# Message stage of a graph network: bias of the second layer as a 128-row float32r product, transposed attributes copied by ScalarE

## The chip, the cores and the metric

The kernel runs on one core of a Trainium2 chip. The metric is device microseconds of one execution. Every number on the kernel before comes from its timed runs or from one profiled execution.

## The reference

Two graph layers stand behind each other: graph attention over 12,500 nodes and 200,000 edges (two attention layers), and then a gated message layer, which is the one that the change touches:

```python
edge_index = jnp.stack([src, dst])
h = jnp.maximum(_layernorm(x), 0.0)
# the message layer; rbf is edge_attr_64, [200000, 64]; h is [12500, 256]
gate = jax.nn.sigmoid(jax.nn.silu(rbf @ W1 + b1) @ W2 + b2)
msg = gate * h[src]
aggr = jax.ops.segment_sum(msg, dst, num_segments=h.shape[0])
upd = jax.nn.silu(jnp.concatenate([h, aggr], axis=-1) @ U1 + c1) @ U2 + c2
x = x + h + upd
```

All is float32. W1 is 64 x 256, W2 is 256 x 256, b2 has 256 numbers.

## The kernel before

The kernel is a chain of stages, each a block in which every engine has its own program: constants, sorting, the tables of visits, twice project and attend, renew, then `pass_messages` (the stage of the change), then `finish_nodes`. Edges are sorted by destination and handled in blocks of 128. A *visit* is one block of 128 edges against one tile of 128 nodes. Four visits make a *turn* (`q` in the code); four turns make a step of 16 visits, with two buffers (`p`). The stage has 417 turns or so.

What the engines do in `pass_messages`, in the order of their programs in turn `q` of the loop:

- **TensorE (PE)**, lines 1461 to 1471. It transposes the attributes of turn q+2 into `psX` (L1419, four products of 128 x 128 with the identity, in float32r), makes the first half of layer two of turn q+1 (`second`, L1440 and L1442), sums two weighted visits by destination (`sums`, L1450), makes layer one of turn q+2 (`first`, L1428, four float32r products of 512 columns), then the second half of layer two (L1440, L1442) and the other two sums. In each half of layer two there are two outputs of 128 edges x 256; each begins with the bias (L1440: ones in three rows times three bfloat16 parts of b2 in three rows) and goes on with two float32 products (L1442). A float32 product appears in the trace as two weight loads and two matmuls, so a bias is followed by four matmuls of L1442. A float32r or bfloat16 product is one load and one matmul.
- **VectorE (DVE)**, lines 1564 to 1586. It copies the transposed attributes from `psX` to `rbfT` (L1526, `turn`), multiplies gathered rows by the gate (L1534, `weigh`), builds the one-hot matrix for the sums (L1543), adds two sums from PSUM to the accumulator (L1552, `add`), splits the attributes of turn q+3 into a leading and a rest half (L1303 to L1305, `halve`), weighs the other half of the visits and adds the other two sums. Each step of four turns begins with `dve.load`, which reads 16 registers.
- **ScalarE (ACT)**, lines 1486 to 1496. Tanh on the first half of layer two (L1483, `gates`), SiLU on layer one of the next turn (L1478, twice), Tanh on the second half.
- **GpSimd (POOL)**, L1400, issues one gather of 128 rows of `h` per visit; **SyncE (SP)**, L1371 to L1376, issues index, node and attribute loads of a step two steps ahead.

The order is written out by hand. Engines wait for each other by counting semaphores: PE's `first` waits for `rbfT_up`, counted by the copy of L1526; `halve` waits for `turned`, counted by the transposes, and PE's transposes wait for `halves_up`, counted by `halve`.

Ahead of the loop, `split_bias` (L1286) makes the three bfloat16 parts of b2 on VectorE, and the accumulator is cleared (L1503).

Of the kernel before, what the change touches and what calls it, by code (L numbers as in the profile page):

```python
# [13 lines left out]
P = 128  # L14
F = 256
# [14 lines left out]
F32R = mybir.dt.float32r  # L30
# [81 lines left out]
def constants(nc, K):  # L112

    with ExitStack() as ctx:
        sb, ps, sem = allocators(nc, ctx, "constants")
        col_i, row_i, head_i, fill = (sb(n, s, I32) for n, s in
                                ((("col_i", [P, P])), ("row_i", [P, 1]), ("head_i", [H, R]), ("fill", [R, 2])))
        iotas, linked = sem("iotas"), sem("dve_linked")
        block = phase_block(nc, ctx, sem)

        @block.gpsimd
        def _(pool):
            pool.iota(col_i[:, :], [[1, P]], base=0, channel_multiplier=0).then_inc(iotas, 1)
            pool.iota(row_i[:, :], [[0, 1]], base=0, channel_multiplier=1).then_inc(iotas, 1)
            pool.iota(head_i[:, :], [[0, U], [1, H]], base=0, channel_multiplier=0).then_inc(iotas, 1)

        @block.vector
        def _(dve):
            link = Linked(dve, linked)
            dve.wait_ge(iotas, 3)  # L130
            link.run(dve.tensor_copy(K.col[:, :], col_i[:, :]))
            link.run(dve.tensor_copy(K.row[:, :], row_i[:, :]))
            link.run(dve.tensor_scalar(K.ident[:, :], K.col[:, :], K.row[:, 0:1], None, ALU.is_equal))
            dve.tensor_copy(K.ident_r[:, :], K.ident[:, :])

            link.run(dve.tensor_scalar(fill[:, 0:1], row_i[0:R, :], H - 1, None, ALU.bitwise_and))
            link.run(dve.tensor_scalar(fill[:, 1:2], row_i[0:R, :], H.bit_length() - 1, None,
                                       ALU.logical_shift_right))
            link.run(dve.tensor_copy(K.hu[:, :], fill[:, :]))
            link.run(dve.tensor_scalar(K.head_of[:, :], K.col[0:R, 0:H], K.hu[:, 0:1], None, ALU.is_equal))  # L140
            link.run(dve.tensor_scalar(K.visit_of[:, :], K.col[0:R, 0:U], K.hu[:, 1:2], None, ALU.is_equal))
            link.run(dve.tensor_copy(K.rows_of[:, :], head_i[:, :]))
            link.run(dve.tensor_scalar(K.rows_of[:, :], K.rows_of[:, :], K.row[0:H, 0:1], None, ALU.is_equal))
            link.run(dve.memset(K.ones[:, :], 1.0))
            link.run(dve.memset(K.every[:, :], 1.0))
            link.run(dve.memset(K.ones3[:, :], 1.0))
            link.run(dve.tensor_copy(K.col3[:, :], K.ident[0:3, 0:3]))
            link.run(dve.memset(K.eps[:, :], EPS))


def pad_edges(nc, S, K, M, src, dst):
# [1157 lines left out]
        ins.then_inc(done, 1)  # L1309


def pass_messages(nc, S, K, M, attr, W1_d, b1_d, W2_d, b2_d, acc):


# [4 lines left out]
    with ExitStack() as ctx:  # L1319
# [15 lines left out]
        W1_high = sb("W1_high", [P, F])  # L1335
        W2 = sb("W2", [P, 2, F])
        b1 = sb("b1", [P, 2])
        b2 = sb("b2", [3, F])
        b2_3 = sb("b2_3", [3, F], BF16)
        part = sb("part", [3, F], BF16)  # L1340
        rest = sb("rest", [3, 2, F])
        psX = ps("psX", [P, 512])
        psH = ps("psH", [P, 2, 512])
        psG = ps("psG", [P, 2, 512])
# [11 lines left out]
        @block.sync  # L1356
        def _(sp):
            regs = [sp.alloc_register(f"sp_block{u}") for u in range(U)]
            sp.dma_start(tile_r[:, :], M.tile.rearrange("(o n) -> o n", o=1)).then_inc(lists_up, 16)
            sp.dma_start(block_r[:, :], M.block.rearrange("(o n) -> o n", o=1)).then_inc(lists_up, 16)  # L1360
            for n in range(2):
                sp.dma_start(W1[n * NR:n * NR + NR, :], W1_d).then_inc(weights_up, 16)
            sp.dma_start(W2[:, :, :], W2_d.rearrange("(k p) f -> p k f", p=P)).then_inc(weights_up, 16)
            sp.dma_start(b1[:, :].unsqueeze(2), b1_d.rearrange("(k p o) -> p k o", p=P, o=1), allow_slow_non_contiguous=True)\
                .then_inc(weights_up, 16)
            sp.dma_start(b2[:, :], b2_d.rearrange("(o f) -> o f", o=1).broadcast_to([3, F])).then_inc(weights_up, 16)
            sp.wait_ge(lists_up, 32)
            sp.wait_ge(M.attr_up, S.attr_copies * 16)

            def tables(i, p):  # L1370
                sp.dma_start(index[:, p, :], M.src_col[:, bass.ds(i * U, U)]).then_inc(index_up[p], 16)  # L1371
                sp.dma_start(local_c[:, p, :], M.local_col[:, bass.ds(i * U, U)]).then_inc(tables_up[p], 16)
                sp.load(regs, block_r[0:1, bass.ds(i * U, U)])
                for u in range(U):
                    b = sp.snap(regs[u], min_val=0, max_val=S.EB - 1)
                    sp.dma_start(rbf[:, p, u, :], attr[bass.ds(b * P, P), :]).then_inc(tables_up[p], 16)  # L1376

            tables(0, 0)
            tables(1, 1)
            with sp.Fori(0, NI // 2) as j:  # L1380
                for p in range(2):
                    i = j * 2 + p

                    sp.wait_ge(gathered[p], j * (16 * U) + 16 * U)
                    sp.wait_ge(hot_up, i * (U // Q) + U // Q)
                    sp.wait_ge(halves_up, i * (U // Q) + U // Q)
                    tables(i + 2, p)
            for p in range(2):
                sp.wait_ge(tables_up[p], (NI // 2 + 1) * 16 * (U + 1))
                sp.wait_ge(index_up[p], (NI // 2 + 1) * 16)  # L1390
# [20 lines left out]
        def _(pe):  # L1411
# [20 lines left out]
            def second(q, c, s):  # L1432

                if c == 0:
                    pe.wait_ge(hidden_up, 2 * q + 2)
                pe.wait_ge(gate_up, 2 * q + c + 1)
                for k in range(2):
                    out = psG[:, c, k * F:k * F + F]
                    e = (c * 2 + k) * P
                    pe.matmul(out, K.ones3[:, :], b2_3[:, :], start=True, stop=False)  # L1440
                    for m in range(2):
                        mm = pe.matmul(out, hidden[:, s % 2, m, e:e + P], W2[:, m, :], start=False, stop=(m == 1))  # L1442
                mm.then_inc(gate_in, 1)
# [29 lines left out]
        @block.scalar  # L1473
        def _(act):
            def silus(q, s):
                for m in range(2):
                    act.wait_ge(hidden_in, 2 * q + m + 1)
                    act.activation(hidden[:, s, m, :], psH[:, m, :], ACT.Silu, bias=b1[:, m:m + 1]).then_inc(hidden_up, 1)  # L1478

            def gates(q, c):  # L1480
                act.wait_ge(gate_in, 2 * q + c + 1)
                act.wait_ge(gate_free, 2 * q + c + 1)
                act.activation(gate[:, c, :, :], psG[:, c, :], ACT.Tanh, scale=0.5).then_inc(gate_up, 1)  # L1483

            def quad(q, s):
                gates(q, 0)
                silus(q + 1, 1 - s)
                gates(q, 1)

            act.sem_inc(gate_up, 2)  # L1490
            act.wait_ge(weights_up, 80)
            silus(0, 0)
            with act.Fori(0, NI * (U // Q) // 2) as pair:
                for s in range(2):
                    quad(pair * 2 + s, s)
            quad(NI * (U // Q), 0)

        @block.vector
        def _(dve):
            link = Linked(dve, linked)  # L1500
            dve.wait_ge(weights_up, 80)
            split_bias(dve, link, K, b2_3, b2, part, rest)
            dve.memset(acc[:, :], 0.0).then_inc(added, CREDIT)  # L1503
            dve.sem_inc(gate_free, 2)
            split_exactly(dve, link, W1_part[:, 0, :], W1_part[:, 1, :], W1_high[:, :], W1[:, :])
# [4 lines left out]
            def halve(q, p, s, j):  # L1510
# [7 lines left out]
                own = rbf[:, p, s * Q:s * Q + Q, :]  # L1518
                high, low = (halves[:, s % 2, :, n, :] for n in range(2))
                split_exactly(dve, LoopLinked(dve, halved, q, 1), high, low, leading[:, :, :], own, halves_up)  # L1520

            def turn(q):
                dve.wait_ge(turned, q + 1)
                if not (isinstance(q, int) and q == 0):
                    dve.wait_ge(hidden_in, 2 * q)
                dve.tensor_copy(rbfT[:, :], psX[:, :]).then_inc(rbfT_up, 1)  # L1526

            def weigh(q, c, p, s, j):

# [23 lines left out]

            halve(0, 0, 0, 0)
            halve(1, 0, 1, 0)
            turn(0)
            halve(2, 0, 2, 0)
            turn(1)
            for s in range(U // Q):
                one_hot(0, s)  # L1560
            for c in range(2):
# [2 lines left out]
            with dve.Fori(0, NI // 2) as j:  # L1564
                for p in range(2):
                    i = j * 2 + p
                    dve.load(regs, tile_r[0:1, bass.ds(i * U, U)])
                    for s in range(U // Q):
# [4 lines left out]
                            k = p * (U // Q) + s + ahead  # L1573
                            return k // (U // Q) % 2, k % (U // Q), j + 1 if k >= 2 * (U // Q) else j

                        turn(q + 2)
                        weigh(q + 1, 0, *at(1))
                        if s == 0:
                            dve.wait_ge(tables_up[1 - p], (j + p) * (16 * (U + 1)) + 16 * (U + 1))
                        one_hot(1 - p, s)  # L1580
                        freed(q + 1, 0)
                        add(q, 0, s, regs)
                        halve(q + 3, *at(3))
                        weigh(q + 1, 1, *at(1))
                        freed(q + 1, 1)
                        add(q, 1, s, regs)
# [194 lines left out]
def build(nc, x, src, dst, attr, W1, al1, ar1, W2, al2, ar2, V1, b1, V2, b2, U1, c1, U2, c2, out):  # L1781
    S = Sizes(x.shape[0], src.shape[0])
    M = Memory(nc, S)
    with ExitStack() as ctx:
# [13 lines left out]
        K.eps = sb("eps", [P, 1])  # L1798
        K.every = sb("every", [P, P])
        K.ident_r = sb("ident_r", [P, P], F32R)  # L1800
        K.unsorted = sb("unsorted", [1, 1], I32)
        M.zeros = sb("zeros", [S.EB * P - S.E, NR])
        M.attr_up = sem("attributes_up")
# [40 lines left out]
```

## Time and profile before

| | |
|---|---|
| time, median of 3 runs | 9466.86 us (9459.51 to 9474.33) |
| profiled execution, span | 9460.8 us |
| mean granted clock of TensorE over the span | 0.817 |
| first transpose of the message stage, last one of the loop | 5641.43 us, 9072 us |
| PE busy in the span | 7465.0 us (79%) |
| VectorE, ScalarE, GpSimd busy | 6165.5, 4709.1, 5203.2 us |

The page lists no other time of the profiled execution than its span; it lies within the range of the three runs, 6 us under their median. The shares of the whole span mix the attention stages, in which PE waits and its clock is often at its lower level, with the message stage, in which it is nearly always busy at full clock. For the change only the stretch from 5640 to 9085 us counts.

In the rows, `PE` is a matmul and `PEld` the load of its weights. A matmul's row is some 0.17 us longer than the time in which its columns go through, so rows of back-to-back matmuls overlap; what one costs is read from the distance between starts.

### The profile page before, as it was taken

What the parts mean: (1) busy time and instruction counts of PE and PEld (TensorE: products, weight loads), DVE (VectorE), ACT (ScalarE), POOL (GpSimd) and SP (SyncE); (2) the same over time, 40 slices, a digit from 0 to 9 for tenths busy, and PEclk for the clock granted to TensorE, in tenths of its full rate; (3) what the DMA queues carried; (4) which work ended last, traced back from release to release, by engine and by line L of the source; (5) the groups of instructions that cost most, each with busy time, mean ns of one, the idle gap of its engine ahead of it and who ended that gap; (6) DMA issues with size and microseconds to landing.
All of it is one profiled execution on the core that took longest, in us unless ns stands there. A gap on an engine that the chain in (4) does not pass through costs nothing. (4 is left out here: it accounts for less than half of the span.)

```text
span 9460.8 us, 167081 instructions
## 1 busy us (share of the span) xinstructions
PE 7465.0 (79%) x30590; PEld 5066.4 (54%) x30591; DVE 6165.5 (65%) x17895; ACT 4709.1 (50%) x16247; POOL 5203.2 (55%) x5301
## 2 busy tenths in 40 slices
PE   0557777777765577777777319999999999999989
PEld 0434444444434344444444207777777777777778
DVE  3357777777765677777777776666666666666643
ACT  0347777777762577777777543222322232223222
POOL 1067777777761777777777434444444444444420
PEclk8766666776678677666666559999999999999999
DMA  3235555555552444444444543222332223323233
GB/s 57 98 113 149 147 149 148 150 149 148 149 142 110 118 128 128 130 129 128 128 131 128 157 149 85 80 80 78 82 81 80 79 79 80 82 80 80 79 93 107
DMA packets 752416, 1061.74 MB, mean 112 GB/s; under 512 B 451805, under 2 KB 540939, under 8 KB 750683
## 3 DMA queue, kind: packets, MB, share of 16 engines
q0 software_dynamic: 266736, 753.44, 28.2%
q1 hardware_dynamic: 485562, 307.90, 11.8%
q8 instruction: 10, 0.16, 0.0%
q14 instruction: 28, 0.22, 0.0%
q10 hardware_dynamic: 80, 0.02, 0.0%
HBM read 976.45 MB, written 137.16 MB: 118 GB/s over the span
## 5 line engine op out<-in xcount | busy, mean ns | idle before, releaser
L957 POOL DMA_INDIRECT attend_G<-table,attend_index x3392 | 3392.0, 1000 | 1171.4 <-issue 869.4
L1004 PE MATMUL attend_psP<-attend_G,attend_hot 128*128 128x260 f32 x6656 | 2835.6, 559 | 549.3 <-DVE all_acc L1132 173.3
L1039 ACT ACTIVATE attend_G<-attend_G 128x64 f32<-128x64 f32 x13312 | 3199.9, 334 | 6.8
L1400 POOL DMA_INDIRECT messages_G<-h,messages_index x1696 | 1656.6, 977 | 1828.5 <-PE messages_psP L1450 788.8
L1004 PEld LDWEIGHTS attend_psP<-attend_G,attend_hot 128*128 128x128 f32 x6656 | 1544.7, 263 | 1155.7 <-ACT attend_G L1039 706.1
L1442 PE MATMUL messages_psG<-messages_W,messages_hidden 128*128 128x256 f32 x6672 | 1888.9, 406 | 0.0
L1483 ACT ACTIVATE messages_gate<-messages_psG 128x512 f32<-128x512 f32 x834 | 497.9, 597 | 2063.0 <-PE messages_psG L1442 2063.0
L1136 DVE TENSOR_TENSOR all_acc<-all_acc,attend_psP 128x260 f32 x3120 | 1312.8, 421 | 192.5 <-DVE all_acc L1136 53.0
L1442 PEld LDWEIGHTS messages_psG<-messages_W,messages_hidden 128*128 128x128 f32 x6672 | 1133.7, 190 | 285.2 <-issue 0.7
L1534 DVE SCALAR_TENSOR_TENSOR messages_G<-messages_gate,messages_G 128x512 f32<-128x512 f32 x834 | 579.2, 695 | 857.4 <-ACT messages_gate L1483 842.5
L1552 DVE TENSOR_TENSOR all_acc<-all_acc,messages_psP 128x256 f32 x1664 | 696.5, 419 | 298.2 <-DVE messages_G L1534 177.1
L1450 PE MATMUL messages_psP<-messages_G,messages_hot 128*128 128x256 f32 x3328 | 854.6, 380 | 0.0
L1478 ACT ACTIVATE messages_hidden<-messages_psH,messages_b 128x512 f32<-128x512 f32 x836 | 528.8, 684 | 344.6 <-PE messages_psH L1428 344.6
L1450 PEld LDWEIGHTS messages_psP<-messages_G,messages_hot 128*128 128x128 f32 x3328 | 634.3, 191 | 84.1
L1028 ACT ACTIVATE attend_shrink<-attend_old 1x4 f32<-1x4 f32 x210 | 42.9, 204 | 1257.6 <-DVE attend_diff L1107 1257.6
L1054 DVE TENSOR_TENSOR attend_hot<-all_col,attend_local_c 128x512 f32<-128x512 f32 x840 | 575.3, 685 | 0.0
L1419 PE MATMUL messages_psX<-all_ident_r,messages_halves 128*128 128x128 f32 x1672 | 312.0, 310 | 324.9 <-DVE messages_halves L1305 324.9
L1428 PE MATMUL messages_psH<-messages_rbfT,messages_W_part 128*128 128x512 f32 x1672 | 525.8, 436 | 22.0 <-DVE messages_rbfT L1526 22.0
L976 PE MATMUL attend_psA<-all_ident,attend_G 128*64 128x128 f32 x210 | 82.4, 392 | 514.7 <-DMA attend_G<-table,attend_index 509.9
L1440 PE MATMUL messages_psG<-messages_b,all_ones 3*128 3x256 bf16 x1668 | 464.3, 278 | 1.1 <-ACT messages_hidden L1478 1.1
L1419 PEld LDWEIGHTS messages_psX<-all_ident_r,messages_halves 128*128 128x128 f32 x1672 | 253.5, 192 | 346.1 <-issue 325.0
L1440 PEld LDWEIGHTS messages_psG<-messages_b,all_ones 3*128 3x128 bf16 x1668 | 151.2, 91 | 459.2 <-issue 428.9
(221 smaller groups left out, 7169.7 us busy)
## 6 DMA issues: line engine op xcount, KB each, us to landing
attend_local_b<-local_row SPq DMA_DIRECT2D x212, 512.0 KB
attend_G<-table,attend_index POOLq DMA_INDIRECT x3392
messages_rbf<-attr SPq DMA_DIRECT2D x1696, 32.0 KB
attr<-in_edge_attr_dram SPq DMA_DIRECT2D x104, 480.0 KB, 4.6
messages_G<-h,messages_index POOLq DMA_INDIRECT x1696
table<-project_row POOLq DMA_DIRECT2D x48, 520.0 KB, 3.4
h<-project_h POOLq DMA_DIRECT2D x24, 512.0 KB, 3.2
renew_hin<-h SPq DMA_DIRECT2D x24, 512.0 KB, 3.8
```

What stands on the lines that cost most here:

```text
L957: pool.indirect_dma_start(G[:, p, u, :], None, M.table, bass.IndirectOffsetOnAxis(index[:, p, u:u + 1], 0))\
L1004: pe.matmul(psP[:, u % BANKS, 0:ROW], hot[:, p, u, :], G[:, p, u, :], start=True, stop=True).then_inc(summed, 1)
L1039: ins = act.activation(row, row, ACT.Copy, scale=G[:, p, u, h * HW + D:h * HW + HW])
L1054: dve.tensor_tensor(hot[:, p, part, :], K.col[:, :].unsqueeze(1).broadcast_to([P, U // 4, P]), local_c[:, p, part].unsqueeze(2).broadcast_ ...
L1136: ins = dve.tensor_tensor(s, s, psP[:, u % BANKS, 0:ROW], ALU.add)
L1400: pool.indirect_dma_start(G[:, p, u, :], None, M.h3, bass.IndirectOffsetOnAxis(index[:, p, u:u + 1], 0))\
L1419: mm = pe.matmul(psX[:, k * P:k * P + P], both, K.ident_r[:, :], start=True, stop=True)
L1440: pe.matmul(out, K.ones3[:, :], b2_3[:, :], start=True, stop=False)
L1442: mm = pe.matmul(out, hidden[:, s % 2, m, e:e + P], W2[:, m, :], start=False, stop=(m == 1))
L1450: pe.matmul(psP[:, c, k, :], hot[:, p, s * Q + v, :], G[:, p, s * Q + v, :], start=True, stop=True).then_inc(summed, 1)
L1534: dve.scalar_tensor_tensor(G[:, p, u:u + 2, :], gate[:, c, :, :], 1.0, G[:, p, u:u + 2, :], ALU.add, ALU.mult)\
L1552: dve.tensor_tensor(a, a, psP[:, c, v % 2, :], ALU.add).then_inc(added, 1)
```

## The change

Three edits in the message stage, and what they need:

1. The bias of layer two is no longer ones(3 x 128) times three bfloat16 parts, but ones(128 x 128) times a 128 x 256 matrix, both in float32r. Row 0 of that matrix is the leading half of b2, row 1 the rest, the other 126 rows are zero; `stack_halves` makes it once. b2 is loaded to all 128 partitions.
2. The copy of the transposed attributes from `psX` to `rbfT` moves from VectorE to ScalarE, at the head of its turn.
3. On VectorE the split of the attributes (`halve`) moves from the middle of the turn to its head, where the copy was.

```diff
+            dve.tensor_copy(K.every_r[:, :], K.every[:, :])
...
+def stack_halves(dve, link, K, out, x, high, low):
+
+    link.run(dve.tensor_scalar(high.bitcast(I32)[:, :], x.bitcast(I32)[:, :], -4096, None, ALU.bitwise_and))
+    link.run(dve.tensor_tensor(low[:, :], x[:, :], high[:, :], ALU.subtract))
+    link.run(dve.tensor_scalar(high[:, :], high[:, :], K.ident[:, 0:1], None, ALU.mult))
+    link.run(dve.scalar_tensor_tensor(out[:, :], low[:, :], K.ident[:, 1:2], high[:, :], ALU.mult, ALU.add))
...
-            sp.dma_start(b2[:, :], b2_d.rearrange("(o f) -> o f", o=1).broadcast_to([3, F])).then_inc(weights_up, 16)
+            sp.dma_start(b2[:, :], b2_d.rearrange("(o f) -> o f", o=1).broadcast_to([P, F])).then_inc(weights_up, 16)
...
-                    pe.matmul(out, K.ones3[:, :], b2_3[:, :], start=True, stop=False)
+                    pe.matmul(out, K.every_r[:, :], b2_part[:, :], start=True, stop=False)
...
+            def turn(q):
+                act.wait_ge(turned, q + 1)
+                if not (isinstance(q, int) and q == 0):
+                    act.wait_ge(hidden_in, 2 * q)
+                act.activation(rbfT[:, :], psX[:, :], ACT.Copy).then_inc(rbfT_up, 1)
+
             def quad(q, s):
+                turn(q + 1)
                 gates(q, 0)
...
+            turn(0)
             silus(0, 0)
...
-            split_bias(dve, link, K, b2_3, b2, part, rest)
+            stack_halves(dve, link, K, b2_part, b2, b2_high, b2_low)
...
-            def turn(q):
-                dve.wait_ge(turned, q + 1)
-                if not (isinstance(q, int) and q == 0):
-                    dve.wait_ge(hidden_in, 2 * q)
-                dve.tensor_copy(rbfT[:, :], psX[:, :]).then_inc(rbfT_up, 1)
-
...
-                        turn(q + 2)
+                        halve(q + 3, *at(3))
                         weigh(q + 1, 0, *at(1))
...
                         add(q, 0, s, regs)
-                        halve(q + 3, *at(3))
                         weigh(q + 1, 1, *at(1))
```

On VectorE, in the second turn of the loop's body, the program before has the copy first, and the split behind the first two additions:

```order
L1526 CAST messages_rbfT<-messages_psX 128x512
L1533 REGISTER_ALU
L1534 SCALAR_TENSOR_TENSOR messages_G<-messages_gate,messages_G 128x512
L1543 TENSOR_TENSOR messages_hot<-all_col,messages_local_c 128x512
...
L1552 TENSOR_TENSOR all_acc<-all_acc,messages_psP 128x256
L1303 TENSOR_SCALAR messages_leading<-messages_rbf 128x256
...
L1304 CAST messages_halves<-messages_leading 128x4x64
L1305 TENSOR_TENSOR messages_halves<-messages_rbf,messages_leading 128x4x64
L1533 REGISTER_ALU
L1534 SCALAR_TENSOR_TENSOR messages_G<-messages_gate,messages_G 128x512
```

The same turn now (lines are some ten further down: L1545 is `weigh`, L1554 the one-hot matrix, L1563 the addition):

```order
L1304 TENSOR_SCALAR messages_leading<-messages_rbf 128x256
L60 REGISTER_ALU
L1305 CAST messages_halves<-messages_leading 128x4x64
L1306 TENSOR_TENSOR messages_halves<-messages_rbf,messages_leading 128x4x64
L1544 ISA
L1545 SCALAR_TENSOR_TENSOR messages_G<-messages_gate,messages_G 128x512
L1554 TENSOR_TENSOR messages_hot<-all_col,messages_local_c 128x512
```

The copy is gone from this engine, and the split stands ahead of the first `weigh` instead of the second one.

On ScalarE, the second turn of the loop's body, before:

```order
L1483 ACTIVATE messages_gate<-messages_psG 128x512 x2
L1477 ISA
L1478 ACTIVATE messages_hidden<-messages_psH,messages_b 128x512
L1477 REGISTER_ALU
L1478 ACTIVATE messages_hidden<-messages_psH,messages_b 128x512
L1483 ACTIVATE messages_gate<-messages_psG 128x512
```

And now (L1492 is `gates`, L1487 `silus`, L1498 the copy):

```order
L1492 ACTIVATE messages_gate<-messages_psG 128x512
L1495 REGISTER_ALU
L1497 REGISTER_ALU
L1498 ACTIVATE messages_rbfT<-messages_psX 128x512
L1492 ACTIVATE messages_gate<-messages_psG 128x512
L1486 REGISTER_ALU
L1487 ACTIVATE messages_hidden<-messages_psH,messages_b 128x512
```

The copy stands between the last Tanh of one turn and the first Tanh of the next. PE's order is unchanged: each bias product stands where it stood, and reads other operands.

## Rows read from the trace of the kernel before

**Rows 1.** Page, the span in 40 slices: granted clock of TensorE, in tenths

```profile
PEclk8766666776678677666666559999999999999999
```

**Rows 2.** Windows: us, busy PE, PEld, DVE, ACT, POOL, clock, DMA, GB/s

```profile
7000.00:7500.00 500.00, 497.27 (x2189) 361.29 (x2188) 312.28 (x670) 149.60 (x244) 233.20 (x244) 1.00 0.30 80
```

**Rows 3.** Waits from 6000 to 9000 us: total us, times, longest

```profile
DVE messages_G L1534 <- ACT messages_gate L1483: 738.2, 635, 1.6
...
PEld messages_psG L1440 <- issue: 374.9, 1095, 0.4
...
PE messages_psH L1428 <- DVE messages_rbfT L1526: 17.5, 45, 0.4
```

**Rows 4.** Timeline of PE: start, us; transposes and layer one of some turns

```profile
7006.82 0.74 PE L1419 MATMUL messages_psX<-all_ident_r,messages_halves 128*128 128x128 f32 x4
...
7044.03 1.19 PE L1428 MATMUL messages_psH<-messages_rbfT,messages_W_part 128*128 128x512 f32 x4 [0.39 <-DVE messages_rbfT L1526]
...
7064.53 0.75 PE L1419 MATMUL messages_psX<-all_ident_r,messages_halves 128*128 128x128 f32 x4
...
7072.65 0.74 PE L1419 MATMUL messages_psX<-all_ident_r,messages_halves 128*128 128x128 f32 x4
```

**Rows 5.** Timeline of PE in narrow windows, single matmuls around biases

```profile
7004.66 0.38 PE L1442 MATMUL messages_psG<-messages_W,messages_hidden 128*128 128x256 f32 x1
7004.97 0.28 PE L1440 MATMUL messages_psG<-messages_b,all_ones 3*128 3x256 bf16 x1
...
7005.50 0.38 PE L1442 MATMUL messages_psG<-messages_W,messages_hidden 128*128 128x256 f32 x1
...
7006.15 0.38 PE L1450 MATMUL messages_psP<-messages_G,messages_hot 128*128 128x256 f32 x1
...
7006.79 0.38 PE L1450 MATMUL messages_psP<-messages_G,messages_hot 128*128 128x256 f32 x1
...
7007.29 0.27 PE L1419 MATMUL messages_psX<-all_ident_r,messages_halves 128*128 128x128 f32 x1
...
7008.02 0.38 PE L1442 MATMUL messages_psG<-messages_W,messages_hidden 128*128 128x256 f32 x1
```

**Rows 6.** Timeline of the weight loads, same stretch

```profile
7004.97 0.09 PEld L1440 LDWEIGHTS messages_psG<-messages_b,all_ones 3*128 3x128 bf16 x1 [0.33 <-issue]
7005.18 0.73 PEld L1442 LDWEIGHTS messages_psG<-messages_W,messages_hidden 128*128 128x128 f32 x4
7005.93 0.84 PEld L1450 LDWEIGHTS messages_psP<-messages_G,messages_hot 128*128 128x128 f32 x4
7006.79 0.63 PEld L1419 LDWEIGHTS messages_psX<-all_ident_r,messages_halves 128*128 128x128 f32 x4
```

**Rows 7.** Timeline of the weight loads in the attention stage

```profile
4003.95 0.50 PEld L1004 LDWEIGHTS attend_psP<-attend_G,attend_hot 128*128 128x128 f32 x2
4004.55 0.15 PEld L982 LDWEIGHTS attend_psE<-all_er,attend_hotT 128*128 128x128 bf16 x1
...
4009.85 0.28 PEld L990 LDWEIGHTS attend_psA<-attend_around,all_rows_of 4*64 4x64 f32 x2 [0.66 <-issue]
```

**Rows 8.** Timeline of PE in narrow windows: float32r matmuls in pairs

```profile
7002.91 0.62 PE L1428 MATMUL messages_psH<-messages_rbfT,messages_W_part 128*128 128x512 f32 x2
...
7007.18 0.39 PE L1419 MATMUL messages_psX<-all_ident_r,messages_halves 128*128 128x128 f32 x2
```

**Rows 9.** Source lines L503, L1428 and L1440: ns minimum, median, maximum

```profile
L503 ACT ACTIVATE visits_local_t<-visits_turned x4: 379/597/598, 169.3 to 171.6; 128x512 f32<-128x512 f32 x3, 128x256 f32<-128x256 f32 x1
...
L1428 PEld LDWEIGHTS messages_psH<-messages_rbfT,messages_W_part x1672: 186/188/338, 5643.3 to 9076.5; 128*128 128x128 f32 x186
...
L1440 PEld LDWEIGHTS messages_psG<-messages_b,all_ones x1668: 89/91/101, 5647.2 to 9078.3; 3*128 3x128 bf16 x186
```

**Rows 10.** Timeline of ScalarE in the finish stage

```profile
9200.29 0.41 ACT L1701 ACTIVATE finish_agg<-all_acc 128x256 f32 x1
9203.27 0.63 ACT L1713 ACTIVATE finish_act<-finish_psH,finish_c 128x128 f32<-128x128 f32 x2 [2.56 <-PE finish_psH L1664]
```

**Rows 11.** Timeline of VectorE around a turn, and a late copy

```profile
7015.24 0.69 DVE L1534 SCALAR_TENSOR_TENSOR messages_G<-messages_gate,messages_G 128x512 f32<-128x512 f32 x1 [1.41 <-ACT messages_gate L1483]
7016.35 0.98 DVE L1552 TENSOR_TENSOR all_acc<-all_acc,messages_psP 128x256 f32 x2 [0.42 <-DVE messages_G L1534]
...
7043.20 0.69 DVE L1526 CAST messages_rbfT<-messages_psX 128x512 fp32r<-128x512 f32 x1 [1.47 <-issue]
```

**Rows 12.** Timeline of VectorE: `split_bias` ahead of the loop, first and last of 11

```profile
5608.35 0.28 DVE L1288 CAST messages_part<-messages_b 3x256 bf16<-3x256 f32 x1 [15.90 <-DMA messages_b<-in_L_gnn_b_dram]
...
5612.14 0.41 DVE L1295 TENSOR_TENSOR messages_b<-messages_b,messages_rest 3x256 bf16<-3x256 bf16 x1
```

More of the change, by code:

```diff
@@ L1337, in pass_messages @@
         b1 = sb("b1", [P, 2])
[L1338 to L1341, printed above, removed]
+        b2 = sb("b2", [P, F])
+        b2_high = sb("b2_high", [P, F])
+        b2_low = sb("b2_low", [P, F])
+        b2_part = sb("b2_part", [P, F], F32R)
         psX = ps("psX", [P, 512])
@@ L1555, in _ @@
             halve(1, 0, 1, 0)
-            turn(0)
             halve(2, 0, 2, 0)
-            turn(1)
             for s in range(U // Q):
@@ L1800, in build @@
         K.ident_r = sb("ident_r", [P, P], F32R)
+        K.every_r = sb("every_r", [P, P], F32R)
         K.unsorted = sb("unsorted", [1, 1], I32)
```

## The prediction

> **What bounds the kernel now.** I read the slices first, to find the stretch of the message stage. Its right-hand part, from about 5650 us on, has the clock at 9 throughout, that is 0.9 or more of the higher level of 2.4 GHz [rows 1]. In one window of it PE is busy for 497 of 500 us at clock 1.00, while VectorE is busy for 312, ScalarE for 150 and GpSimd for 233, and DMA for 0.30 of its time [rows 2]. So PE sets the pace, and only two things can shorten the stage: less time in PE's own stream, or fewer waits of PE. The list of waits gives both [rows 3]. PE waited for VectorE's copy of the attributes in 45 places, 17.5 us in all; and the weight load of the bias was held back 1095 times for 374.9 us by nothing that the profile names. A busy share of 99% doesn't show this second thing, since a matmul's row is longer than its columns take and covers the hole.
>
> The length of a turn is the distance between two transposes. Eight turns run from 7006.82 to 7072.65, 65.83 us or 8.23 each; an undisturbed one, 7064.53 to 7072.65, takes 8.12 [rows 4].
>
> **The bias product, the large term.** What a bias costs is read from single matmuls [rows 5]. From 7005.50 to 7006.15 three matmuls of 256 columns start, so one takes 0.215 us. From the last L1442 ahead of a bias (7004.66) to the second one behind it (7005.50) pass 0.84 us. Two matmuls would be 0.43, so the bias takes 0.41. The loads say why [rows 6]. Loads of L1442, L1450 and L1419, all of 128 rows, follow each other with no idle mark: each is made while the matmul before it runs. The bias's load, of 3 rows, stands idle for 0.33 and starts at 7004.97, 0.31 behind the start of the matmul ahead of it, where 0.215 would do: 0.10 of waiting. The next L1442's load starts only at 7005.18, when the bias is through, and its own duration is exposed as well.
>
> Two things differ between the bias and its neighbours: 3 rows instead of 128, and bfloat16 instead of float32. The attention stage tells them apart [rows 7]. There a bfloat16 load of all 128 rows (L982) follows the float32 loads with no idle mark, and a float32 load of 4 rows (L990) stands idle for 0.66. So the number of rows holds a load back, not the format, and the new bias has 128 rows.
>
> The Trainium skill states the opposite for loads: in "TensorE: Matmul & The Clock Gate", Part 3, a weight load overlaps running matmuls only where its row group differs from theirs. By that rule the loads of 128 rows should be the ones that wait, and the trace does not agree (no idle mark on L1450 at 7005.93 behind L1442). If it held for the new bias, the outcome would be that of the rival "both loads held" below.
>
> What will the new bias take? Two float32r matmuls in a row [rows 8] give, after the duration of one (0.39 of 512 columns, 0.27 of 128) is taken off the pair, 0.23 us for 512 columns and 0.12 for 128. The first halved is 0.115 for 256 columns. The second is what a load takes while the matmul is short, and it also bounds the time in which the next L1442's weights come in behind the bias. Both say 0.11 to 0.12. I take 0.11, as the estimate of a bias with both its loads hidden: a gain of 0.30. From below it can't be under the 0.11 of its columns. From above, if nothing is hidden, it is today's 0.41 with the recorded load of 128 rows (188 ns) in place of that of 3 rows (91 ns) [rows 9]: 0.51, a loss of 0.10.
>
> A turn has four biases. Two stand between blocks of L1442 and one behind layer one: 0.30 each. The fourth stands behind the transposes: from the last L1419 (7007.29) to the second L1442 (7008.02) pass 0.73, and 0.11 + 0.11 + 0.215 = 0.43 would do, again 0.30. But a transpose's row begins a little early (the first stands at 7006.82 [rows 4], only 0.03 behind an L1450 that needs 0.215 [rows 5]), so I count 0.26. Together 3 x 0.30 + 0.26 = 1.16 us a turn. With 1668 biases [rows 9] there are 417 turns: 484 us.
>
> **The copy on ScalarE.** The late copies stand at the heads of steps: L1526 at 7043.20 comes after 1.47 of VectorE's own issue time (the load of 16 registers, and the loop's branch) [rows 11], and layer one then waits [rows 4]. Over eight turns the stalls are 65.83 - 8 x 8.13 = 0.79 us; 417/8 x 0.79 = 41 us. On ScalarE the copy stands behind the Tanh of the half before, which ends some 0.65 behind that half's last matmul. The two sums (4 x 0.215) and the transposes (4 x 0.11) take 1.3 us after it, so ScalarE is free when the transposes end. A copy of 512 columns from PSUM took 597 ns there [rows 9]. Layer one comes 1.95 (half of layer two) + 0.86 (sums) = 2.8 us after the transposes, so 0.6 of copy and its signals are hidden with 2 us to spare, and the stall is gone in every turn. I take the whole 41. Bounds: nothing, if another wait of the same size takes its place, and 41. Queued behind the copy on ScalarE is the Tanh that waits for a half finished 1.95 us after the transposes: it is not delayed. A reload of function tables would cost more, but Copy and SiLU alternate on ScalarE in the finish stage with no table load between them [rows 10].
>
> **The split at the head of VectorE's turn.** It moves three instructions, no DMA, 1.1 us ahead. Behind it now stand the first weigh of the turn, the one-hot matrix and the first additions. Their users are far off: the weighed rows go into sums of the next turn, and the accumulator's PSUM is written again a turn later. VectorE's turn then runs: Tanh 0.60 behind the half, weigh 0.69, 0.42 until its signal, additions 0.98 [rows 11], at most 1.47 for registers, split 1.1. That is 5.3 us after the half's last matmul in the worst turn, and PE wants this split more than 7 us after it. SP waits for the split before it loads the next tables, so these are asked for earlier in the turn, by some 2 us, and the gathers with them. Cost zero; the cover is the turn of PE.
>
> **Ahead of the loop.** `split_bias` took from 5608.35 to 5612.55 [rows 12]; four instructions on 128 x 256 take about 1.8 (those of 3 x 256 took 0.28 to 0.41 each, so I count 0.45 with signals). 2 us are saved, at most 4. A broadcast of b2 to 128 partitions and one more copy in the constants are below 1 us.
>
> **The sum.** 484 + 41 + 2 = 527 us off 9460.8 leaves 8934 for an execution such as the profiled one. The median of the runs lies 6 us above that span, so I forecast 8940. A turn would take 8.13 - 1.16 = 6.97 us. Per turn VectorE is busy for 312/500 x 8.23 = 5.14 today and 4.45 without the copy, ScalarE for 2.46 and 3.06 with it, GpSimd for 3.84 [rows 2]. All stay below 6.97.
>
> **Rivals.** *Half held*: the bias's own load is hidden, but that of the float32 L1442 behind a float32r matmul is not. For it speaks that no row here shows a float32 load behind a float32r matmul (today a bias always stands between); against it that a float32r load behind a float32 one is hidden (L1419 behind L1450 [rows 6]). The bias then takes 0.11 + 0.10 (wait) + 0.11 (load) = 0.32, the gain is 0.09 x 1668 = 150, and the time 9467 - 150 - 43 = 9274.
>
> *Slower columns*: float32r of 256 columns goes at the pace of a float32 matmul, 0.215. Rows 8 speak against it, for 512 and 128 columns. Gain 0.20 x 1668 = 334; time 9467 - 334 - 43 = 9090.
>
> *VectorE decides*: if all of its idle time today (8.23 - 5.14 = 3.09 a turn) stayed, its turn would be 4.45 + 3.09 = 7.54, and the time 9467 - 417 x (8.23 - 7.54) = 9179. For it speaks that its weigh waits for the Tanh in 635 places [rows 3]; against it that this is waiting for PE, which comes sooner.
>
> *Both loads held, slower*: the format does hold loads back where it changes, on both sides of the bias. The slot is 0.51, a loss of 0.10 x 1668 = 167 against a gain of 43: 9591. It turns into a loss as soon as the slot passes 0.41 + 43/1668 = 0.436. L1419's loads behind L1450 and L982's behind L1004 speak against it.
>
> **Chances.** Forecast 0.80, for its own range of 8905 to 8990 (a bias between 0.09 and 0.13 and a stall half kept); half held 0.06; slower columns 0.05; VectorE 0.06; slower 0.03. A range of 8895 to 9095 takes in the forecast and slower columns, and leaves out 0.15. About 0.2% is what a measurement can tell from no change: faster 0.96, within 0.01, slower 0.03.
>
> **What would show it.** Right: the idle mark of 0.33 ahead of the bias's load is gone, from the last L1442 ahead of a bias to the second behind it pass 0.54 instead of 0.84, transposes stand 6.97 apart in all turns alike, and PE waits for no copy. Layer one waiting for ScalarE would refute the second term, transposes waiting for the split the third. A bias load without an idle mark but with one ahead of the L1442 that follows means half held. Equal PE rows with gaps that end at VectorE or at a gather would mean a new bound. I am wrong altogether if the turn stays above 7.3.

## The result

The changed kernel took 8969.25 us (median of 4 runs, 8965.75 to 8971.27) against 9467.26 for the kernel before: ratio 0.9475, 95% interval 0.9462 to 0.9489. 8940 was forecast, with a range of its own of 8905 to 8990. The profiled execution spans 8969.6 us, 491 less than before.

Where the time went is read from marks in the timelines of the two profiled executions: the first load of the message stage, its first transpose, the last transpose, and the end of the span.

| us | before | after | difference |
|---|---|---|---|
| up to the message stage's first load | 5603.46 | 5606.51 | +3.05 |
| from there to the first transpose | 37.97 | 36.65 | -1.3 |
| 417 turns, first transpose to last | 3431.1 | 2938.4 | -492.7 |
| last transpose to the end | 388.4 | 388.0 | -0.3 |

The first line is not touched by the change. The first load of this stage lay between 5588 and 5621 us in the profiles of this study, so up to some 30 us of the difference between two executions can come from ahead of it. Stages are therefore compared from this load on where the profiles are used.

### The profile page after: what moved, and what is told of

The parts are those of the page before. It is cut to its first block and busy times, and to the rows that moved or that the text cites. A ratio compares the mean times of both kernels' runs of the same rounds, so it can differ in the third digit from the quotient of the medians.

```text
span 8969.6 us, 167490 instructions
## 1 busy us (share of the span) xinstructions
PE 6970.6 (78%) x30590; PEld 5168.1 (58%) x30591; DVE 5867.8 (65%) x17471; ACT 4959.2 (55%) x16665; POOL 5210.8 (58%) x5301
## 5 line engine op out<-in xcount | busy, mean ns | idle before, releaser
L1451 PE MATMUL messages_psG<-messages_W,messages_hidden 128*128 128x256 f32 x6672 | 1674.5, 379 | 0.0
L1451 PEld LDWEIGHTS messages_psG<-messages_W,messages_hidden 128*128 128x128 f32 x6672 | 1145.9, 189 | 128.3
L1492 ACT ACTIVATE messages_gate<-messages_psG 128x512 f32<-128x512 f32 x834 | 497.9, 597 | 1048.1 <-PE messages_psG L1451 1040.8
L1545 DVE SCALAR_TENSOR_TENSOR messages_G<-messages_gate,messages_G 128x512 f32<-128x512 f32 x834 | 576.9, 692 | 665.2 <-ACT messages_gate L1492 649.5
L1563 DVE TENSOR_TENSOR all_acc<-all_acc,messages_psP 128x256 f32 x1664 | 696.2, 418 | 293.6 <-DVE messages_G L1545 170.3
L1487 ACT ACTIVATE messages_hidden<-messages_psH,messages_b 128x512 f32<-128x512 f32 x836 | 529.5, 684 | 309.0 <-PE messages_psH L1437 308.9
L1449 PE MATMUL messages_psG<-messages_b_part,all_every_r 128*128 128x256 f32 x1668 | 646.7, 388 | 0.0
L1428 PE MATMUL messages_psX<-all_ident_r,messages_halves 128*128 128x128 f32 x1672 | 312.8, 311 | 323.8 <-DVE messages_halves L1306 323.8
L1428 PEld LDWEIGHTS messages_psX<-all_ident_r,messages_halves 128*128 128x128 f32 x1672 | 253.2, 192 | 345.6 <-issue 323.9
L1498 ACT ACTIVATE messages_rbfT<-messages_psX 128x512 fp32r<-128x512 f32 x418 | 249.6, 597 | 358.4 <-PE messages_psX L1428 358.2
```

Source lines behind the costliest of these rows:

```text
L1428: mm = pe.matmul(psX[:, k * P:k * P + P], both, K.ident_r[:, :], start=True, stop=True)
L1449: pe.matmul(out, K.every_r[:, :], b2_part[:, :], start=True, stop=False)
L1545: dve.scalar_tensor_tensor(G[:, p, u:u + 2, :], gate[:, c, :, :], 1.0, G[:, p, u:u + 2, :], ALU.add, ALU.mult)\
L1563: dve.tensor_tensor(a, a, psP[:, c, v % 2, :], ALU.add).then_inc(added, 1)
```

## The profile after

The page's groups of the three edited lines (line, engine, operation, tiles, shapes, count | busy us, mean ns | idle before, releaser):

```profile
L1449 PE MATMUL messages_psG<-messages_b_part,all_every_r 128*128 128x256 f32 x1668 | 646.7, 388 | 0.0
L1437 PE MATMUL messages_psH<-messages_rbfT,messages_W_part 128*128 128x512 f32 x1672 | 539.4, 444 | 0.8 <-ACT messages_rbfT L1498 0.8
L1498 ACT ACTIVATE messages_rbfT<-messages_psX 128x512 fp32r<-128x512 f32 x418 | 249.6, 597 | 358.4 <-PE messages_psX L1428 358.2
```

The bias's matmul now has longer rows than before (388 ns against 278) and yet the stage is faster, so a row's length can't be read as a cost: it contains waiting that lies beside the matmul before. The copy took 597 ns on ScalarE, as the copy in [rows 9] had promised, and layer one waited 0.8 us for it in the whole stage.

Windows of the changed kernel (busy PE, PEld, DVE, ACT, POOL, clock, DMA share, GB/s), which answer to [rows 2]:

```profile
7000.00:7500.00 500.00, 500.00 (x2561) 442.41 (x2560) 315.05 (x712) 217.10 (x356) 275.02 (x286) 1.00 0.35 94
```

PE did 2561 matmuls in 500 us instead of 2189. Busy time of PE grew by 3 us in the window and its work by 17%; what was removed was hidden inside "busy". VectorE does more instructions in nearly the same busy time (712 in 315 us, 670 in 312 before), and the DMA share went from 0.30 to 0.35.

The timeline of the weight loads, for [rows 6]:

```profile
7006.13 0.19 PEld L1449 LDWEIGHTS messages_psG<-messages_b_part,all_every_r 128*128 128x128 f32 x1
7006.24 0.74 PEld L1451 LDWEIGHTS messages_psG<-messages_W,messages_hidden 128*128 128x128 f32 x4
7007.01 0.19 PEld L1449 LDWEIGHTS messages_psG<-messages_b_part,all_every_r 128*128 128x128 f32 x1
7007.22 0.74 PEld L1451 LDWEIGHTS messages_psG<-messages_W,messages_hidden 128*128 128x128 f32 x4
7007.99 0.84 PEld L1459 LDWEIGHTS messages_psP<-messages_G,messages_hot 128*128 128x128 f32 x4
```

No idle mark stands ahead of a bias any more, nor ahead of the L1451 behind it, and the list of waits from 6000 to 8600 us names neither PE nor a weight load. Single matmuls of PE, from narrow windows, for [rows 5]:

```profile
7003.73 0.38 PE L1451 MATMUL messages_psG<-messages_W,messages_hidden 128*128 128x256 f32 x1
7003.76 0.47 PE L1449 MATMUL messages_psG<-messages_b_part,all_every_r 128*128 128x256 f32 x1
...
7004.28 0.38 PE L1451 MATMUL messages_psG<-messages_W,messages_hidden 128*128 128x256 f32 x1
...
7006.08 0.28 PE L1428 MATMUL messages_psX<-all_ident_r,messages_halves 128*128 128x128 f32 x1
...
7006.57 0.38 PE L1451 MATMUL messages_psG<-messages_W,messages_hidden 128*128 128x256 f32 x1
```

From the last L1451 ahead of a bias to the second behind it pass 0.55 us; two matmuls are 0.43, so a bias costs 0.12 (0.41 before). From the last transpose to the second L1451 pass 0.49 to 0.50 (0.73 before). The bias's own row starts only 0.03 behind the matmul ahead of it, which needs 0.215, so such a start can't be when its columns began.

Transposes of the changed kernel, for [rows 4]:

```profile
7005.60 0.75 PE L1428 MATMUL messages_psX<-all_ident_r,messages_halves 128*128 128x128 f32 x4
7012.64 0.75 PE L1428 MATMUL messages_psX<-all_ident_r,messages_halves 128*128 128x128 f32 x4
...
7054.84 0.75 PE L1428 MATMUL messages_psX<-all_ident_r,messages_halves 128*128 128x128 f32 x4
```

A turn takes 7.03 us, and so do all of the loop but the first ones: (7054.84 - 7005.60)/7 = 7.034.

## The experiments

Each time is compared with that of the kernel before on the same chip; the ratio is what carries over from one chip to another. The ratio of the changed kernel is 0.9475. The code cuts show the lines that matter, with ... for what is left out.

**Edit 1 alone** (bias over 128 rows; copy on VectorE and split in the middle as before):

```diff
-                    pe.matmul(out, K.ones3[:, :], b2_3[:, :], start=True, stop=False)
+                    pe.matmul(out, K.every_r[:, :], b2_part[:, :], start=True, stop=False)
...
```

> Edit 1 alone: the 128-row float32r bias, with the copy on VectorE at the head of its turn and the split in the middle, as before. Theory (the bias shortens PE's turn by 1.09 us, and VectorE's copy then comes later against a shorter turn): turns without a register load take 7.03 us; at the heads of steps the late copy, which cost 0.15 and 0.67 us in the turn of 8.13, costs about 0.6 us more, because layer one is wanted that much sooner: some 2.0 us per eight turns, 105 us in all, so 8969 + 105 = 9075 us. Rival A (the terms add up: the copy is worth the 41 us that it cost before): 9010 us. Rival B (VectorE becomes the bound of every turn): turns of 7.5 us and more, 9160 us.

Measured: 9056.19 us, ratio 0.9574 (0.9558 to 0.9590). Six of eight turns take 7.03 us, the two at the heads of steps 7.69 and 8.20. PE's timeline shows the two waits for the copy:

```profile
7029.09 1.19 PE L1437 MATMUL messages_psH<-messages_rbfT,messages_W_part 128*128 128x512 f32 x4 [0.40 <-DVE messages_rbfT L1535]
...
7058.39 1.19 PE L1437 MATMUL messages_psH<-messages_rbfT,messages_W_part 128*128 128x512 f32 x4 [0.91 <-DVE messages_rbfT L1535]
```

The stalls are 0.66 + 1.17 = 1.83 us per eight turns, some 95 us in all, against 0.79 per eight and 41 us before. The terms don't add up as rival A has it: the late copy is on VectorE's clock, and a shorter turn of PE meets it earlier. Rival B is refuted, since six of eight turns wait for nothing.

**Edit 2 alone** (copy on ScalarE, old bias, split in the middle):

```diff
             def quad(q, s):
+                turn(q + 1)
                 gates(q, 0)
...
-                        turn(q + 2)
                         weigh(q + 1, 0, *at(1))
```

> Edit 2 alone: ScalarE copies the transposed attributes; bias of three bfloat16 rows and the place of the split as before. Theory: all turns take 8.13 us alike, layer one waits for no copy, 9467 - 41 = 9426 us. Rival (another wait of the same size takes the place of the late copy): 9467 us with a mean turn of 8.23.

Measured: 9417.56 us, ratio 0.9954 (0.9938 to 0.9971), a gain of 27 to 59 us. The turns of the loop are 8.12 to 8.14 us without a stall, and no wait of PE for another engine is listed from 6000 to 8600 us. So this edit was worth some 40 us by itself, and some 90 in company with edit 1 (0.9574 against 0.9475).

**Two rows in float32r** (the 126 rows left out hold zeros):

```diff
-                    pe.matmul(out, K.every_r[:, :], b2_part[:, :], start=True, stop=False)
+                    pe.matmul(out, K.every_r[0:2, :], b2_part[0:2, :], start=True, stop=False)
```

> The changed kernel, with the bias product cut to the two rows that are not zero (ones of 2 x 128 times 2 x 256, still float32r). Theory (a load of few rows is held until the matmul before it is through, whatever its format, and the next full load after it too): the idle mark of about 0.3 us stands ahead of the bias's load again, the bias takes 0.41 to 0.51 us instead of 0.12, and the time is 8969 + 0.29 to 0.39 x 1668 = 9450 to 9620 us. Rival (it is the format that counts, not the rows): no idle mark, 8969 us.

Measured: 9580.2 us, ratio 1.0129 (1.0112 to 1.0146): slower than before, although the stalls of the copy are gone. Its weight loads:

```profile
7005.78 0.18 PEld L1449 LDWEIGHTS messages_psG<-messages_b_part,all_every_r 2*128 2x128 f32 x1 [0.33 <-issue]
7006.09 0.73 PEld L1451 LDWEIGHTS messages_psG<-messages_W,messages_hidden 128*128 128x128 f32 x4
```

The mark of 0.33 is back, and the load itself takes 0.18 instead of the 0.09 of a bfloat16 load of 3 rows. A turn is 8.52 us: (8.52 - 7.03)/4 = 0.37 more per bias, 0.49 in all.

**Three parts in bfloat16 over 128 rows**:

```diff
-        b2_part = sb("b2_part", [P, F], F32R)
+        b2_part = sb("b2_part", [P, F], BF16)
...
-            stack_halves(dve, link, K, b2_part, b2, b2_high, b2_low)
+            split_bias(dve, link, K, b2_part, b2, part, rest, K.ident)
...
-        K.every_r = sb("every_r", [P, P], F32R)
+        K.every_r = sb("every_r", [P, P], BF16)
```

> The changed kernel, with the bias in bfloat16 again but over all 128 rows (ones of 128 x 128 times three parts of b2 in rows 0 to 2 and zeros below). Theory (rows count, not the format): loads are hidden as with float32r, turns of 6.95 to 7.05 us, 8935 to 8975 us. Rival (bfloat16 between float32 matmuls holds the loads back): turns of 8.1 us, 9430 us.

Measured: 8943.55 us, ratio 0.9458 (0.9442 to 0.9474). With the two runs before, rows and format are told apart: bfloat16 over 128 rows is as hidden as float32r over 128, float32r over 2 rows is held as bfloat16 over 3. The row count decides; a product's rows are those of its load and of its matmul alike, and no run parts the two. The turn is even shorter, 6.98 us. Matmuls around its bias (L1451 here, L1453 behind it; the first two between blocks, the other two behind the transposes):

```profile
7006.28 0.27 PE L1451 MATMUL messages_psG<-messages_b_part,all_every_r 128*128 128x256 bf16 x1
7006.39 0.38 PE L1453 MATMUL messages_psG<-messages_W,messages_hidden 128*128 128x256 f32 x1
...
7008.52 0.28 PE L1451 MATMUL messages_psG<-messages_b_part,all_every_r 128*128 128x256 bf16 x1
7008.64 1.03 PE L1453 MATMUL messages_psG<-messages_W,messages_hidden 128*128 128x256 f32 x4
```

The same place behind the transposes in the changed kernel:

```profile
7006.19 0.33 PE L1449 MATMUL messages_psG<-messages_b_part,all_every_r 128*128 128x256 f32 x1
7006.36 1.03 PE L1451 MATMUL messages_psG<-messages_W,messages_hidden 128*128 128x256 f32 x4
```

Between blocks a bfloat16 bias takes 0.11 us, against 0.12 in float32r. Most of the 0.055 us by which the turn is shorter lies behind the transposes: there the first product of layer two starts 0.12 behind the bfloat16 bias and 0.17 behind the float32r one, and from the last transpose to the second product the medians over 387 turns are 0.455 and 0.497, which is 0.042. The two biases between blocks bring 0.007 each, the one behind layer one nothing. Behind layer one the bfloat16 load still has an idle mark of 0.27 (`PEld messages_psG L1451 <- issue: 99.7, 367, 0.3` in the list of waits), and the bias costs 0.12 there all the same; in the kernel before, the load behind the transposes had no mark and its bias cost 0.24 more than now. So a mark is a hint, and the distance between starts is the measure.

**64 and 100 rows in float32r**, as with two rows, `[0:64, :]` and `[0:100, :]`, one run each:

> The changed kernel with the bias product over the first 64 rows (62 of them zero). Theory (any load of fewer rows than its neighbours is held): an idle mark ahead of the bias's load, a bias of some 0.49 us as with two rows, turns of 8.5 us, 9580 us. Rival (only loads of very few rows are held): turns of 7.03 us, 8969 us.

> The changed kernel with the bias product over the first 100 rows (98 of them zero). Theory in its strict form (every row must be covered): as with 64 rows, 9580 us. Rival (it is enough that the operand reaches into the last quarter of the rows): turns of 7.03 us, 8969 us. I hold the two equally likely.

Measured: 9578.63 and 8979.32 us, against 9480.39 for the kernel before on that chip. Loads of the two kernels:

```profile
7007.61 0.18 PEld L1449 LDWEIGHTS messages_psG<-messages_b_part,all_every_r 64*128 64x128 f32 x1 [0.33 <-issue]
```

```profile
7005.55 0.19 PEld L1449 LDWEIGHTS messages_psG<-messages_b_part,all_every_r 100*128 100x128 f32 x1
```

64 rows cost as much as two (turns of 8.53 us), 100 nothing that counts (7.05). Each time is of one run, but the turns are alike throughout each profile. The strict form of the theory falls; where between 64 and 100 the step lies was not tried.

**Edit 3 taken back** (split in the middle again):

```diff
-                        halve(q + 3, *at(3))
                         weigh(q + 1, 0, *at(1))
...
+                        halve(q + 3, *at(3))
                         weigh(q + 1, 1, *at(1))
```

> The changed kernel with edit 3 taken back: the split of the attributes stands in the middle of VectorE's turn again, as before the change. Theory (the split has more than a microsecond of room in either place): turns of 7.03 us and 8969 us, no difference. Rival (with the shorter turn PE's transposes would wait for a split in the middle, so edit 3 carries part of the gain): transposes wait for the split, turns of 7.3 us and more, 9080 us.

Measured: 8984.01 us, ratio 0.9476 (0.9463 to 0.9489), turns of 7.03 us. Edit 3 is worth nothing here in either direction.

**The accumulator cleared by ScalarE.** The first turns after the change had lost some time: the first three took 3.71, 6.86 and 15.54 us, 5.0 more than three turns of 7.03, while before they took 3.75, 10.95 and 9.74, as much as three of 8.13. The timelines of GpSimd and VectorE there (changed kernel) name a suspect:

```profile
5614.96 27.07 POOL L1409 DMA_INDIRECT messages_G<-h,messages_index  x1 [0.30 <-issue]
...
5619.74 21.29 DVE L1520 MEMSET all_acc<- 128x25480 f32 x1 [5.45 <-issue]
...
5661.66 1.53 DVE L1545 SCALAR_TENSOR_TENSOR messages_G<-messages_gate,messages_G 128x512 f32<-128x512 f32 x2 [13.94 <-DMA messages_G<-h,messages_index]
```

A gather, elsewhere of 0.95 us, lasts from 5614.96 to 5642.03, and the memset ends at 5641.03. It begins 4.8 us ahead of the memset's row, in the 5.45 us of VectorE's idle time that no named wait explains. In the kernel before the same stood there, with a memset to 5639.30:

```profile
5613.69 26.57 POOL L1400 DMA_INDIRECT messages_G<-h,messages_index  x1 [0.30 <-issue]
...
5618.01 21.29 DVE L1503 MEMSET all_acc<- 128x25480 f32 x1 [5.45 <-issue]
...
5657.61 1.53 DVE L1534 SCALAR_TENSOR_TENSOR messages_G<-messages_gate,messages_G 128x512 f32<-128x512 f32 x2 [8.30 <-DMA messages_G<-h,messages_index]
```

The new splitting of the bias is shorter, so the memset begins sooner after the first gather and two gathers less are out ahead of it. VectorE's wait ahead of the first weigh, which needs all 16, grew from 8.30 to 13.94 us, but the weigh itself came only 1.0 us later: 55.15 us behind the stage's first load instead of 54.15.

```diff
+            act.activation(acc[:, :], acc[:, :], ACT.Copy, scale=0.0).then_inc(added, CREDIT)
             act.wait_ge(weights_up, 80)
             turn(0)
...
-            dve.memset(acc[:, :], 0.0).then_inc(added, CREDIT)
```

> The changed kernel, with the accumulator cleared by ScalarE (a copy with scale 0) at the head of its stage instead of by VectorE's memset of 21.3 us. Theory (GpSimd's gathers stand still while VectorE's memset runs: a gather of 27.07 us ends 1.00 us behind the memset's end; the first weigh waits for all 16 gathers): no gather takes longer than 1.5 us, the 16 gathers are issued within 21 us, layer one starts when ScalarE is done with the clearing, some 23 us after the stage's first load, and the first weigh comes some 24 us sooner: 8945 us. Rival (the long gather waits for the DMA queue and not for VectorE): a gather of some 27 us stays, the first weigh is not sooner, 8969 us.

Measured: 8962.17 us, ratio 0.9449 (0.9436 to 0.9462). ScalarE's clearing, and GpSimd in the same stretch:

```profile
5621.23 21.44 ACT L1507 ACTIVATE all_acc<-all_acc 128x25480 f32<-128x25480 f32 x1 [11.91 <-PEq L102]
```

```profile
5629.59 0.99 POOL L1409 DMA_INDIRECT messages_G<-h,messages_index  x1 [0.30 <-issue]
5630.89 0.94 POOL L1409 DMA_INDIRECT messages_G<-h,messages_index  x1 [0.30 <-issue]
```

No gather of the head is long any more, the idle time of 5.45 us is gone with the memset, and the first weigh comes 29.4 us behind the stage's first load instead of 55.2. The rival is refuted: it was VectorE's memset that the gather waited for; how it holds the gather back, no run shows. 0.9449 x 9467 = 8945 is what was expected. The whole stage, from its first load to that of the finish stage, took 2966 us in the profiles instead of 2990.

**A faster version.** Two more kernels begin from bfloat16 over 128 rows: one with the same bias in the finish stage, one with ScalarE's clearing as well.

```diff
-                pe.matmul(psO[:, k % 2, 0:F], K.ones3[:, :], c2_3[:, :], start=True, stop=False)
+                pe.matmul(psO[:, k % 2, 0:F], K.every_r[:, :], c2_3[:, :], start=True, stop=False)
...
```

> The kernel with the bfloat16 bias over 128 rows, and the same edit in the finish stage, where the bias of the last layer (98 of them) is still three rows. Theory (the hold of a few-row load is worth some 0.30 us there too, and PE sets that stage's pace): 98 x 0.30 = 29 us off the finish stage, which takes 360 us behind its first load; 8954 - 29 = 8925 us against a kernel before of 9467. Rival (ScalarE or VectorE takes over in the finish stage): less than 10 us, 8945 to 8955.

> As finish_too, and the accumulator of the message stage cleared by ScalarE. Theory: the head of the message stage is 20 us shorter than in finish_too (24 were measured with the float32r bias, of which the longer splitting of the bias gives back some), 8905 us against a kernel before of 9467. Rival (the head is not sooner, because the splitting of the bias in three parts over 128 rows is now what the first products wait for): 8925 us.

Measured: 8920.22 us, ratio 0.9431 (0.9419 to 0.9444), and 8899.66 us, ratio 0.9404 (0.9391 to 0.9416). The first time lies near its forecast (0.9431 x 9467 = 8928), but by luck: the finish stage became only 15 us shorter in the profiles than with the bfloat16 bias alone (358.5 against 373.9), not 29, and 11 us of the two profiles' difference lie ahead of the message stage. The biases of two tiles of it, in the timeline of the changed kernel's matmuls and in that of the first new kernel's weight loads:

```profile
8622.91 0.28 PE L1679 MATMUL finish_psO<-finish_c,all_ones 3*128 3x256 bf16 x1
...
8626.40 0.28 PE L1679 MATMUL finish_psO<-finish_c,all_ones 3*128 3x256 bf16 x1
```

```profile
8800.03 0.10 PEld L1681 LDWEIGHTS finish_psO<-finish_c,all_every_r 128*128 128x128 bf16 x1
...
8803.23 0.10 PEld L1681 LDWEIGHTS finish_psO<-finish_c,all_every_r 128*128 128x128 bf16 x1
```

The waits for the loads of `xh` in this stage (total us, times, longest), in the changed kernel and in the new one:

```profile
PE finish_psT L1664 <- DMA finish_xh<-xh: 24.0, 2, 23.9
```

```profile
PE finish_psT L1666 <- DMA finish_xh<-xh: 36.6, 23, 23.8
```

A tile takes 3.20 us instead of 3.49, which is the 29. But PE now waits for a load of `xh` at nearly every group of four tiles, 23 times where it waited twice in the changed kernel, and the tiles at these places take 14 us more in all. So half of the gain turned into a wait for DMA, neither the theory nor its rival. ScalarE's clearing made the message stage 25 us shorter in the profiles (2941 against 2967), where 20 were foreseen. This last kernel is faster than the kernel before by 6.0% and than the changed one by some 0.7%.

## Why the prediction was right

**What bounds the stage: right.** PE did, and still does; every turn has the same length, and what it lost was inside its busy rows. The reading that told it was the unnamed idle time of the bias's weight load.

**The bias: mechanism right, term too large.** 1.16 us a turn was foreseen, and 8.13 - 7.03 = 1.10 came; over 417 turns some 458 us instead of 484. The step that was mis-sized is the slot of the new bias. I took 0.11 from a range of "0.11 to 0.12"; it is 0.12, so the gain was 0.29 at three places instead of 0.30. Behind the transposes it was 0.24 instead of 0.26: there layer two starts 0.17 behind the bias. The reason held where the trace was read across stages: rows, not format, which the runs with 2, 64, 100 and 128 rows and with two formats at 128 rows show. The rivals *half held*, *slower columns* and *both loads held* fall with the 0.12. *Both loads held* gives the time of the two-row kernel, which 1.0129 x 9467 = 9589 puts beside its price of 9591; but there the rows hold the loads, not the format as that rival has it.

By the Trainium skill's rule ("TensorE: Matmul & The Clock Gate", Part 3) a load overlaps running matmuls only where its row group differs from theirs, so loads of 128 rows between matmuls of 128 rows would have waited. These runs do not agree: loads of 100 and 128 rows cost no wait there (turns of 7.05 and 7.03 us), while those of 2, 3 and 64 rows do.

**The copy: right in sum, wrong as a separate price.** PE waits for no copy any more. It was worth some 41 us in the old turn, as was worked out and as edit 2 alone shows within its interval of 27 to 59; but without it edit 1 would have left 95 us of stalls. The sum came out because it took the stall away from the end state, in which there is none.

**The split: right.** Nothing, as the run without it shows. VectorE did not become the bound; its rival falls.

**Ahead of the loop: wrong in sign, small.** 2 us were to be saved. The splitting went from 4.20 to 1.66 us, but its first instruction came 6.12 instead of 4.89 us behind the first load, waiting for b2, so the broadcast that was put below 1 us cost 1.2, and 1.3 were left at the first transpose. The first three turns then took 5 us more than three turns of 7.03. The memset that follows the splitting shuts GpSimd's gathers out and now starts with fewer of them issued, but that moved the first weigh by 1.0 us only. The rest is gain that could not show: the head waits for the gathers however fast PE is, and from the first load to the fourth turn's transposes it took 62.8 us instead of 62.4, although a turn of the loop had become 1.1 us shorter. The two-row kernel, with the same splitting and its first weigh at 55.22, lost 0.7 us against three of its turns of 8.52. I had priced the step by its own length, and the turns as if all 417 were bound by PE.

In sum: of 525 us for turns 493 came, 32 less; 26 of these are the turn of 7.03 instead of 6.97, 5 the first turns. Another 3 us of the profiled span lie ahead of the stage. The forecast misses the median by 29 and not by 36 because the 6 us added for the median did not recur: this time the median equals the span of the profile, which is luck.

## What to carry to other kernels

Where PE is "busy" for 99%, compare the distance between starts of equal matmuls with and without a small product between them: a product of 2, 3 or 64 rows between full ones cost 0.41 to 0.49 us here, the same product padded with zeros to all rows 0.11 to 0.12. When the bound engine's turn gets shorter, price every stall against the new turn: a late producer that cost 41 us cost 95 then. Where a stage's first turns wait for something else, as for the gathers here, they gain nothing. And the next stage with the same edit may turn half its gain into a DMA wait, as the finish stage did.

## What was not expected of the hardware

Between full matmuls 64 rows cost as much as 2, and 100 as little as 128. A bfloat16 bias over 128 rows made a turn 0.055 us shorter than float32r, 0.042 of it behind the transposes. One of GpSimd's gathers, 0.95 us elsewhere, lasted 27.07 us beside VectorE's memset of 128 x 25480 and ended 1.00 us behind it; beside ScalarE's clearing of the same buffer (21.44 us) gathers took 0.94 to 1.02 us.
